# A whole half's reciprocals spread in one run of 64-row matmul pairs, with two normalises back to back, in a two-layer attention-interaction kernel

## The chip, the cores and the metric

The kernel runs on one NeuronCore of one Trainium2 chip. The metric is the device time of one launch in microseconds (us). The kernel before took 2636.58 us (median of 3 runs, 2636.28 to 2637.46). The engines are TensorE (PE in the rows; PEld is its weight load), VectorE (DVE), ScalarE (ACT), GpSimd (POOL), and SyncE (SP), which issues the DMAs.

## The reference

Two layers of the same form, with 512 batch entries b, 32 channels k, 40 fields f and 200 outputs per layer:

```python
for wq, wk, wv, cw in params:                 # two layers
    x0_wk = inputs * wk                       # (b, f, k), f = 40
    x0_wv = inputs * wv
    xi_wq = res * wq                          # (b, g, k), g = 40, then 200
    phi   = einsum('bfk,bgk->bkfg', x0_wk, xi_wq)
    alpha = softmax(phi, axis=2)              # over f
    x     = alpha * transpose(x0_wv, (0, 2, 1))[:, :, :, None]
    out   = einsum('bkc,cj->bjk', x.reshape(Bb, Kk, -1), cw[0])   # c = f * g, j = 200
    outs.append(out)
    res = out
return concatenate(outs, axis=1).sum(axis=-1)
```

phi is an outer product for each (b, k). The softmax of the second layer has 512 x 32 x 40 x 200 exponentials. The sum over k is taken before the second layer's last product, since that product is linear.

## The kernel before, in words

The rows (b, k) are cut into 128 tiles (TILES) of 128 rows, or 4 batch entries each. `body(t)` of each engine works on several tiles at once: the second layer of tile t, and the first layer of tile t + 3 and later. Each engine has its own program, written out by hand in its order, and the engines meet at semaphores. A loop (`Fori`) holds most of the bodies; those at the start and the end are unrolled.

For the second layer a tile is cut into two halves h of 4 units each (GU = 4). For each half:

- TensorE forms the arguments of the exponentials in ten chunks (`arg_chunk`, L360), each two bf16 matmuls into one of the three banks of psA. A chunk waits until ScalarE has read its bank.
- ScalarE takes the exponential of a chunk into E (`exps`, L589).
- `sums` (L376) adds E over the fields: 20 matmuls of a 32-column weight, whose outputs lie in the four 32-partition groups of psS, one for each unit.

When both halves are summed, VectorE forms the reciprocal (L843) and splits it in three bf16 parts that add up to it (`part_step`: L847, L849, L851 and L853, which finish steps 1 to 4; parts 0, 1, 2 are there after steps 1, 3, 4). Then, for each half again:

- `spread` (L388) brings the reciprocals to all 128 partitions of psB. It has six bf16 matmuls for each pair of units p: three parts, two units. Its weight bck picks the rows of one unit of r_part, out of all 128.
- `normalise` (L858) multiplies E of the pair of units by psB, on VectorE.
- `ksum` (L403, L408) multiplies by the values v_st and sums over k, into psZ. `z_copy` (L870) takes psZ to zS, from where DMAs write it to memory.

psB is one bank, so the spread of the second pair waits for the normalise of the first, and the four spreads and normalises of a tile take turns. psB has the bank's columns 0 to 399.

Between these stand the first layer's pieces for tile T = t + 3: `l0_transpose` (L422) in four rounds j of 4, 4, 1 and 4 transposes, alternately into the two banks of psM; `chunk_copy` (L600) takes each to y0T on ScalarE; and `l0_product` (L430) multiplies in 13 steps, in bank 0 of psM.

TensorE's body goes, for h = 0: chunks 0 to 2, sums of half 1 of tile t - 1, ksum of half 1 of tile t - 2, chunks 3 to 5, transposes 0 and 1, spread (0, 0), chunk 6, transpose 2, chunk 7, transpose 3, products, chunk 8, products, chunk 9, spread (0, 1), a product. For h = 1: chunks 0 to 2, l0_ksum, sums of half 0 of tile t, ksum of half 0 of tile t - 1, spread (1, 0), chunks 3 to 5, products, chunk 6, products, chunk 7, products, spread (1, 1), chunks 8 and 9, products. On VectorE the body goes: reciprocal and its parts, ks_copy, z_copy, normalise (0, 0) and (0, 1), small work of the first layer (L838 to L816), normalise (1, 0) and (1, 1), q_product.

After the loop a last stage transposes the summed E (L471) and multiplies it by the second layer's weights (L456), in 64 rounds.

Of the kernel before, what the change touches and what calls it, by code (L numbers as in the profile page):

```python
# [6 lines left out]
G = J  # L7
# [48 lines left out]

def pos(n):
    return not isinstance(n, int) or n > 0

# [5 lines left out]
def cin_kernel(nc, x_rows, x_units, w_rows, wv_units, cw0, cw1, ident_d, sum_f, bcast_k, sum_k, col_mask, diag_m, out):  # L65
# [3 lines left out]
    with ExitStack() as ctx:  # L69
# [60 lines left out]
        psB = pb("psB", [P, 512])  # L130
        psZ = pb("psZ", [P, 512])
        psM = pb("psM", [P, 2, 512])
# [218 lines left out]
        def _(pe):  # L351
# [17 lines left out]
            def sums(t, h, e):  # L369
                i = 2 * t + h  # L370
                pe.wait_ge(exp_done, (i + 1) * CHUNKS)
                if h == 0 and pos(t):
                    pe.wait_ge(part_step, 4 * t)
                for fa in range(FA):
                    for ul in range(GU):
                        mm = nc.tensor.matmul(psS[32 * ul:32 * ul + 32, 0:G], ones_f[:, h], E[:, e, fa, ul * G:(ul + 1) * G],  # L376
# [47 lines left out]

            def l0_product(T, c0, c1):
                pe.wait_ge(misc_used, MISC * T + (4 if c1 > 9 else 3))
                for i in range(c0, c1):
                    c = PRODUCT0[i]
                    n = min(CH0, C0 - c * CH0)
                    mm = nc.tensor.matmul(psM[:, 0, 0:J], y0T[0:n, c, :], cw0_sb[0:n, c, :], start=i == 0, stop=i == NCH0 - 1)  # L430
# [18 lines left out]
            def last_product(n, r):  # L449
# [5 lines left out]
                for c in range(4 * r, 4 * r + 4):  # L455
                    mm = nc.tensor.matmul(psA[:, n % 3, 0:J], y0T[0:CH1, (c % 8), :], big[0:CH1, c, :], start=c == 0, stop=c == NCH1 - 1)  # L456
                mm.then_inc(f_mm, 1)

            def last_round(n, r):
# [10 lines left out]
                for c in range(4 * r, 4 * r + 4):  # L470
                    mm = nc.tensor.transpose(psM[0:CH1, r % 2, (c % 4) * P:(c % 4 + 1) * P], zb[:, n % 2, c * CH1:(c + 1) * CH1], ident[:])  # L471
# [514 lines left out]
```

## Time and profile before

| | us |
|---|---|
| median of 3 runs | 2636.58 |
| profiled execution | 2634.68 |
| its span | 2632.9 |
| TensorE, matmuls busy | 2577.3 |
| TensorE, weight loads busy | 2183.6 |
| VectorE busy | 2078.5 |
| GpSimd busy | 2089.9 |
| ScalarE busy | 1763.0 |

The span is from the first to the last instruction of one execution that the hardware profiler took. Busy times are sums over the span, and engines work at the same time. Matmuls are pipelined: one lasts longer than the step to the next, so the step is read from the starts. An f32 matmul of the program stands in the trace as two records. A row of the timeline merges neighbouring instructions of one kind: its start, the time to the end of the last, the engine, the line, and how many. The ends of matmuls are modelled, and some records can be missing.

### The profile page before, as it was taken

To read this page: it belongs to the slowest core of one execution; us is meant where nothing else is said; L and a number is where in the kernel's file an instruction comes from. 1 tells how busy PE (TensorE), PEld (TensorE's weight loads), DVE (VectorE), ACT (ScalarE), POOL (GpSimd) and SP (SyncE) were. 2 spreads that over 40 slices of the span, in tenths; PEclk is the share of its full clock that TensorE was granted. 3 is DMA by queue.
4 is the path that set the end of the run, shared out by engine and by line. 5 is a ranking of instruction groups with operands and counts; after the bars stand their busy time and mean duration, and the time that the engine had idled before them with its cause. 6 is when DMAs were issued, how large, how long until landed. Compare 5 with 4: busy or idle time off the path is not lost.

```text
span 2632.9 us, 106198 instructions
## 1 busy us (share of the span) xinstructions
PE 2577.3 (98%) x35456; PEld 2183.6 (83%) x35456; DVE 2078.5 (79%) x2577; ACT 1763.0 (67%) x4097; POOL 2089.9 (79%) x1729
## 2 busy tenths in 40 slices
PE   4999999999999999999999999999999999999899
PEld 3888888888888888888888888888888888888699
DVE  6788888888888888888888888888888888888620
ACT  2767676776767676777767676777767676767522
POOL 7888888888888888888888888888888888888100
PEclk8999999999999999999999999999999999999999
DMA  3422222222222222222222222222222222223295
GB/s 131 123 57 59 59 56 60 53 64 51 60 58 58 58 58 60 52 64 52 60 56 59 58 56 59 54 63 50 62 56 58 58 58 59 54 62 92 59 234 106
DMA packets 420895, 178.20 MB, mean 68 GB/s; under 512 B 343152, under 2 KB 419952, under 8 KB 420080
## 3 DMA queue, kind: packets, MB, share of 16 engines
q1 hardware_dynamic: 420848, 177.55, 29.2%
q8 instruction: 32, 0.52, 0.1%
q14 instruction: 15, 0.12, 0.0%
HBM read 96.59 MB, written 80.77 MB: 67 GB/s over the span
## 4 chain that ended last, share of the span: by engine, by line
PE 96%; DVE 2%; POOL 1%; ACT 0%; issue 0%; DMA 0%; DVEq 0%; SPq 0%; POOLq 0%; ACTq 0%
PE psM L430 22%; PE psS L376 17%; PE psA L360 17%; PE psZ L403 13%; PE psB L388 11%; PE psM L422 7%; PE psA L456 3%; PE psZ L408 3%; PE psS L441 1%; PE psM L471 1%; DVE E L858 1%; POOL arg L709 0%; DVE psS L843 0%; DVE t L801 0%; DVE arg L821 0%
## 5 line engine op out<-in xcount | busy, mean ns | idle before, releaser
L589 ACT ACTIVATE E<-psA 128x400 f32<-128x400 f32 x2560 | 1168.5, 512 | 694.2 <-PE psA L360 694.0
L858 DVE TENSOR_TENSOR E<-E,psB 128x2000 f32<-128x2000 f32 x512 | 1138.3, 2223 | 253.6 <-PE psB L388 253.2
L430 PE MATMUL psM<-cw_sb,y0T 124*128 124x200 f32 (+1 forms) x3328 | 741.5, 343 | 0.0
L360 PE MATMUL psA<-q_st,a_diag 128*128 128x200 bf16 x5120 | 669.5, 250 | 7.9 <-ACT E L589 5.7
L360 PEld LDWEIGHTS psA<-q_st,a_diag 128*128 128x128 bf16 x5120 | 505.0, 118 | 91.4 <-issue 42.9
L430 PEld LDWEIGHTS psM<-cw_sb,y0T 124*128 124x128 f32 (+1 forms) x3328 | 532.5, 191 | 16.3
L376 PE MATMUL psS<-E,ones_f 128*32 128x200 f32 x10240 | 484.5, 334 | 0.8 <-ACT E L589 0.8
L737 POOL TENSOR_TENSOR arg<-arg,rec 128x1600 f32<-128x1600 f32 x124 | 357.4, 2882 | 155.6 <-DVE rec L816 155.6
L739 POOL TENSOR_TENSOR arg<-arg,s 128x1600 f32<-128x1600 f32 x124 | 452.4, 3648 | 9.7
L403 PE MATMUL psZ<-E,v_st 128*32 128x200 f32 x8192 | 393.3, 333 | 0.0
L376 PEld LDWEIGHTS psS<-E,ones_f 128*32 128x32 f32 x10240 | 307.6, 109 | 102.1 <-ACT E L589 1.0
L709 POOL TENSOR_TENSOR arg<-arg,m 128x1600 f32<-128x1600 f32 x128 | 370.4, 2894 | 21.7 <-POOL arg L705 19.8
L705 POOL TENSOR_TENSOR arg<-s 128x1600 f32<-128x1600 f32 x128 | 370.9, 2898 | 7.7 <-PE psM L422 7.5
L388 PE MATMUL psB<-r_part,bck 128*128 128x200 bf16 x3072 | 350.7, 250 | 8.2 <-DVE E L858 6.5
L403 PEld LDWEIGHTS psZ<-E,v_st 128*32 128x32 f32 x8192 | 264.9, 110 | 82.2 <-DVE E L858 1.0
L388 PEld LDWEIGHTS psB<-r_part,bck 128*128 128x128 bf16 x3072 | 257.7, 97 | 75.4 <-issue 41.2
L422 PE MATMUL psM<-ident,arg 128*124 128x128 f32 (+1 forms) x1664 | 249.6, 277 | 34.0 <-DVE arg L823 21.4
L843 DVE RECIPROCAL psS<-psS 128x200 f32<-128x200 f32 x128 | 181.4, 1417 | 118.1 <-PE psS L376 118.1
L600 ACT COPY y0T<-psM 124x512 f32<-124x512 f32 (+1 forms) x512 | 256.9, 530 | 9.9 <-PE psM L422 9.9
L688 POOL TENSOR_TENSOR v_st<-big,wv_mask 128x256 f32<-128x256 f32 (+1 forms) x512 | 221.8, 465 | 36.4 <-PE psZ L408 36.4
L810 DVE TENSOR_REDUCE sum<-arg 128x40 f32<-128x1600 f32 x128 | 231.8, 1811 | 9.3 <-ACT arg L594 9.2
L422 PEld LDWEIGHTS psM<-ident,arg 128*124 128x124 f32 (+1 forms) x1664 | 188.1, 141 | 36.5 <-issue 32.0
(49 smaller groups left out, 2019.5 us busy)
## 6 DMA issues: line engine op xcount, KB each, us to landing
q_st<-q_parts SPq DMA_DIRECT2D x256, 200.0 KB, 3.6
a_diag<-a_parts SPq DMA_DIRECT2D x2048, 3.8 KB
q_parts<-q_out SPq DMA_DIRECT2D x128, 250.0 KB, 2.0
E<-z_dram SPq DMA_DIRECT2D x64, 250.0 KB, 9.2
q_parts<-q_out SPq DMA_DIRECT2D x128, 100.0 KB, 2.0
z_dram<-zS SPq DMA_DIRECT2D x512, 25.0 KB, 1.5
out<-ks SPq DMA_DIRECT2D x512, 0.8 KB
z_dram<-zS SPq DMA_DIRECT2D x512, 12.5 KB, 1.4
```

The lines of the kernel that those rows point to most:

```text
L360: mm = nc.tensor.matmul(psA[:, bank, j * G:(j + 1) * G], a_diag[:, s, u, :, fa], q_st[:, s, u, :], start=True, stop=True)
L376: mm = nc.tensor.matmul(psS[32 * ul:32 * ul + 32, 0:G], ones_f[:, h], E[:, e, fa, ul * G:(ul + 1) * G], start=h == 0 and fa == 0, stop=h = ...
L388: mm = nc.tensor.matmul(psB[:, j * G:(j + 1) * G], bck[:, h, 2 * p + j, :], r_part[:, n, :], start=n == 0 and j == 0, stop=n == 2, skip_gr ...
L403: nc.tensor.matmul(psZ[32 * fa:32 * fa + 32, a * G:(a + 1) * G], v_st[:, s, unit(h, ul), fa, :], E[:, e, fa, ul * G:(ul + 1) * G], start=h ...
L422: mm = nc.tensor.transpose(psM[0:n, bank, (c - lo) * P:(c - lo + 1) * P], arg0[:, s_of[0], c * CH0:c * CH0 + n], ident[:])
L430: mm = nc.tensor.matmul(psM[:, 0, 0:J], y0T[0:n, c, :], cw0_sb[0:n, c, :], start=i == 0, stop=i == NCH0 - 1)
L589: nc.scalar.activation(E[:, e, c // 2, (c % 2) * 2 * G:(c % 2 + 1) * 2 * G], psA[:, ARG_BANK[c], 0:2 * G], ACT.Exp).then_inc(exp_done, 1)
L705: nc.gpsimd.tensor_tensor(a3, s0[:, s, 0].unsqueeze(2).to_broadcast((P, F, F)), s0[:, s, 1].unsqueeze(1).to_broadcast((P, F, F)), ALU.mult ...
L709: nc.gpsimd.tensor_tensor(a3, a3, m0[:].unsqueeze(2).to_broadcast((P, F, F)), ALU.subtract).then_inc(arg0_done, 1)
L737: nc.gpsimd.tensor_tensor(a3, a3, rec0[:].unsqueeze(2).to_broadcast((P, F, F)), ALU.mult).then_inc(norm0_done, 1)
L739: nc.gpsimd.tensor_tensor(a3, a3, s0[:, s, 2].unsqueeze(1).to_broadcast((P, F, F)), ALU.mult).then_inc(y0_done, 1)
L858: v.tensor_tensor(x, x, psB[:, 0:2 * G].unsqueeze(1).to_broadcast((P, FA, 2 * G)), ALU.mult).then_inc(norm_done, 1)
```

## The change

Six edits go together.

- psB becomes two banks. `spread` now does a whole half in one run of 12 matmuls. Each takes only 64 rows of the weight and of r_part: unit j = 0 of a pair has partitions 0 to 63, unit j = 1 partitions 64 to 127, and they write bank 0 and bank 1 of psB, all 128 partitions of it. The spread waits for step 4 of the parts before its first matmul, and its completion is counted once for each half.
- To make that possible, `sums` puts unit ul into the partition group `sum_tile(ul)`, that is 0, 2, 1, 3 for ul = 0 to 3, and bck follows.
- `normalise` (now L880) reads its 400 factors as 200 from each bank. The two normalises of a half wait for the same spread.
- Spread (0) stands where spread (0, 0) stood and spread (1) where spread (1, 0) stood; (0, 1) and (1, 1) are gone from their places. In the last tile spread (1) comes ahead of the ksum, as (1, 0) did.
- The bank for the second psB bank comes from psM, which is now one bank. The odd transpose rounds (j = 1, 3) go into psZ, the bank of ksum. So transpose 1 waits for the z_copy of tile t - 2, and ksum of half 0 waits for the fourth chunk_copy.
- `z_copy` moves from VectorE to ScalarE, behind chunks 0 to 2 and the first q_cast of h = 0, ahead of chunks 3 and 4 (for the last two tiles it stays on VectorE). The last stage transposes into banks 1 and 2 of psA, and its products take turns in bank 0 of psA and psM, with one round less of room.

```diff
-        psB = pb("psB", [P, 512])
+        psB = pb("psB", [P, 2, 512])
-        psM = pb("psM", [P, 2, 512])
+        psM = pb("psM", [P, 512])
+        turn = (psM, psZ)
...
-            def spread(t, h, p):
+            def spread(t, h):
                 i = 2 * t + h
-                if pos(2 * i + p):
-                    pe.wait_ge(norm_done, 2 * i + p)
-                for n in range(3):
-                    if h == 0 and p == 0:
-                        pe.wait_ge(part_step, 4 * t + (1, 3, 4)[n])
-                    for j in range(2):
-                        mm = nc.tensor.matmul(psB[:, j * G:(j + 1) * G], bck[:, h, 2 * p + j, :], r_part[:, n, :],
-                                              start=n == 0 and j == 0, stop=n == 2, skip_group_check=True)
+                if pos(i):
+                    pe.wait_ge(norm_done, 2 * i)
+                if h == 0:
+                    pe.wait_ge(part_step, 4 * t + 4)
+                for p in range(2):
+                    for n in range(3):
+                        for j in range(2):
+                            rows = slice(64 * j, 64 * j + 64)
+                            mm = nc.tensor.matmul(psB[:, j, p * G:(p + 1) * G], bck[rows, h, 2 * p + j, :], r_part[rows, n, :],
+                                                  start=n == 0 and p == 0, stop=n == 2, skip_group_check=True)
                 mm.then_inc(spread_done, 1)
...
+                    if live(t + 4):
+                        pe.wait_ge(misc_used, MISC * (t + 4) + 4)
...
+                if j == 1 and pos(T - 4):
+                    pe.wait_ge(z_copied, T - 4)
...
-                    mm = nc.tensor.transpose(psM[0:n, bank, (c - lo) * P:(c - lo + 1) * P], arg0[:, s_of[0], c * CH0:c * CH0 + n], ident[:])
+                    mm = nc.tensor.transpose(turn[bank][0:n, (c - lo) * P:(c - lo + 1) * P], arg0[:, s_of[0], c * CH0:c * CH0 + n], ident[:])
...
-                        if live(t - 1):
-                            spread(t - 1, 1, 1)
...
-                        if live(t - 1):
-                            spread(t - 1, 0, 1)
...
+            def z_copy(T, s):
+                act.wait_ge(z_done, 2 * T + 2)
+                if pos(T - 1):
+                    act.wait_ge(z_stored[s], 16 * Z_DMAS * (T // 2))
+                nc.scalar.copy(zS[:, s], psZ[:, 0:2 * G]).then_inc(z_copied, 1)
...
-                dve.wait_ge(spread_done, 2 * (2 * t + h) + p + 1)
+                dve.wait_ge(spread_done, 2 * t + h + 1)
                 x = E[:, e, :, p * 2 * G:(p + 1) * 2 * G]
-                v.tensor_tensor(x, x, psB[:, 0:2 * G].unsqueeze(1).to_broadcast((P, FA, 2 * G)), ALU.mult).then_inc(norm_done, 1)
+                x = x.rearrange("p f (j g) -> p f j g", j=2)
+                v.tensor_tensor(x, x, psB[:, :, p * G:(p + 1) * G].unsqueeze(1).to_broadcast((P, FA, 2, G)), ALU.mult).then_inc(norm_done, 1)
```

TensorE, the loop's h = 0, between the ksum and the sums; L360 is a chunk, L422 a transpose, L430 a product, L388 a spread. Before:

```order
192 L422 MATMUL psM<-ident,arg 124x128 x8
...
195 L388 MATMUL psB<-r_part,bck 128x200 x2
...
197 L388 MATMUL psB<-r_part,bck 128x200 x2
...
199 L388 MATMUL psB<-r_part,bck 128x200 x2
...
214 L360 MATMUL psA<-q_st,a_diag 128x200 x2
...
216 L388 MATMUL psB<-r_part,bck 128x200 x6
217 L430 MATMUL psM<-cw_sb,y0T 128x200
```

The same stretch now; L369 is a chunk, L439 a transpose, L447 a product, L401 the spread:

```order
191 L439 MATMUL psM<-ident,arg 124x128 x4
192 L439 MATMUL psZ<-ident,arg 124x128 x4
...
194 L396 ISA
195 L401 MATMUL psB<-r_part,bck 128x200 x12
...
210 L369 MATMUL psA<-q_st,a_diag 128x200 x2
211 L447 MATMUL psM<-cw_sb,y0T 128x200
```

The six matmuls behind chunk 9 have joined the six ahead of chunk 6, and the waits between the parts have become one ahead of all (the ISA row).

TensorE, the loop's h = 1, from the end of ksum (L408, now L423) to chunk 8. Before:

```order
227 L408 MATMUL psZ<-E,v_st 32x200 x4
...
229 L388 MATMUL psB<-r_part,bck 128x200 x6
...
243 L430 MATMUL psM<-cw_sb,y0T 128x200 x2
...
245 L388 MATMUL psB<-r_part,bck 128x200 x6
...
247 L360 MATMUL psA<-q_st,a_diag 128x200 x2
```

Now:

```order
222 L423 MATMUL psZ<-E,v_st 32x200 x4
...
224 L401 MATMUL psB<-r_part,bck 128x200 x12
...
237 L447 MATMUL psM<-cw_sb,y0T 128x200 x2
...
239 L369 MATMUL psA<-q_st,a_diag 128x200 x2
```

The second spread has moved from between the products and chunk 8 to right behind the ksum.

## Rows read from the trace of the kernel before

**Rows 1.** The page: the chain that ended last, by engine and by line.

```profile
PE 96%; DVE 2%; POOL 1%; ACT 0%; issue 0%; DMA 0%; DVEq 0%; SPq 0%; POOLq 0%; ACTq 0%
PE psM L430 22%; PE psS L376 17%; PE psA L360 17%; PE psZ L403 13%; PE psB L388 11%; PE psM L422 7%; PE psA L456 3%; PE psZ L408 3%; PE psS L441 1%; PE psM L471 1%; DVE E L858 1%; POOL arg L709 0%; DVE psS L843 0%; DVE t L801 0%; DVE arg L821 0%
```

**Rows 2.** Busy time in one stretch: TensorE, loads, VectorE, ScalarE, GpSimd; clock, DMA share.

```profile
1200.00:1300.00 100.00, 100.00 (x1399) 84.65 (x1392) 83.33 (x104) 69.49 (x162) 85.23 (x69) 1.00 0.26 60
```

**Rows 3.** Waits over the whole span: us in total, times, longest.

```profile
ACT E L589 <- PE psA L360: 694.0, 697, 3.6
DVE E L858 <- PE psB L388: 253.2, 263, 2.6
...
PEld psB L388 <- DVE E L858: 25.9, 68, 1.5
```

**Rows 4.** Timeline of TensorE, one tile: start us, us, engine, line, count.

```profile
1205.87 1.91 PE L376 MATMUL psS<-E,ones_f 128*32 128x200 f32 x40
1207.60 1.53 PE L403 MATMUL psZ<-E,v_st 128*32 128x200 f32 x32
1208.95 0.52 PE L408 MATMUL psZ<-E,v_st 128*32 128x200 f32 x8
1209.40 0.72 PE L360 MATMUL psA<-q_st,a_diag 128*128 128x200 bf16 x6
1209.96 1.04 PE L422 MATMUL psM<-ident,arg 128*124 128x128 f32 x8
1210.83 0.68 PE L388 MATMUL psB<-r_part,bck 128*128 128x200 bf16 x6
1211.35 0.34 PE L360 MATMUL psA<-q_st,a_diag 128*128 128x200 bf16 x2
...
1213.95 0.34 PE L360 MATMUL psA<-q_st,a_diag 128*128 128x200 bf16 x2
1214.12 0.68 PE L388 MATMUL psB<-r_part,bck 128*128 128x200 bf16 x6
1214.64 0.53 PE L430 MATMUL psM<-cw_sb,y0T 124*128 124x200 f32 x2
1215.00 0.68 PE L360 MATMUL psA<-q_st,a_diag 128*128 128x200 bf16 x6
...
1219.23 0.69 PE L388 MATMUL psB<-r_part,bck 128*128 128x200 bf16 x6
...
1222.88 0.69 PE L388 MATMUL psB<-r_part,bck 128*128 128x200 bf16 x6
...
1225.07 1.90 PE L376 MATMUL psS<-E,ones_f 128*32 128x200 f32 x40
```

**Rows 5.** Timeline of VectorE, the same tile.

```profile
1210.60 0.37 DVE L853 TENSOR_TENSOR r_part<-psS,r_part 128x200 bf16<-128x200 f32 x1
...
1211.07 0.57 DVE L870 COPY zS<-psZ 128x400 f32<-128x400 f32 x1
1211.56 2.23 DVE L858 TENSOR_TENSOR E<-E,psB 128x2000 f32<-128x2000 f32 x1
1214.84 2.24 DVE L858 TENSOR_TENSOR E<-E,psB 128x2000 f32<-128x2000 f32 x1 [1.05 <-PE psB L388]
```

**Rows 6.** Timeline of ScalarE, the same tile.

```profile
1209.82 0.90 ACT L589 ACTIVATE E<-psA 128x400 f32<-128x400 f32 x2 [1.93 <-PE psA L360]
1210.60 1.08 ACT L600 COPY y0T<-psM 124x512 f32<-124x512 f32 x2
...
1214.32 0.50 ACT L589 ACTIVATE E<-psA 128x400 f32<-128x400 f32 x1 [0.37 <-PE psA L360]
```

**Rows 7.** Weight loads of the spread and of a product: ns min/median/max.

```profile
L388 PEld LDWEIGHTS psB<-r_part,bck x3072: 95/98/100, 83.7 to 2516.4; 128*128 128x128 bf16 x192
...
L430 PEld LDWEIGHTS psM<-cw_sb,y0T x3328: 186/190/337, 24.7 to 2446.4; 124*128 124x128 f32 x180, 112*128 112x128 f32 x16
```

**Rows 8.** Timeline of the weight loads, 1219.20 to 1219.32.

```profile
1219.23 0.11 PEld L388 LDWEIGHTS psB<-r_part,bck 128*128 128x128 bf16 x2 [0.32 <-issue]
```

More of the change, by code:

```diff
@@ L54, in exp_first, with past, sum_tile @@
     return starts(t) and t != -2
+def past(t):
+    return isinstance(t, int) and t >= TILES
 def pos(n):
     return not isinstance(n, int) or n > 0
+def sum_tile(ul):
+    return 2 * (ul % 2) + ul // 2
 def unit(h, ul):
@@ L373, in sums @@
                     pe.wait_ge(part_step, 4 * t)
+                if h == 0 and not live(t + 2):
+                    pe.wait_ge(ks_copied, TILES)
                 for fa in range(FA):
                     for ul in range(GU):
-                        mm = nc.tensor.matmul(psS[32 * ul:32 * ul + 32, 0:G], ones_f[:, h], E[:, e, fa, ul * G:(ul + 1) * G],
+                        mm = nc.tensor.matmul(psS[32 * sum_tile(ul):32 * sum_tile(ul) + 32, 0:G], ones_f[:, h], E[:, e, fa, ul * G:(ul + 1) * G],
                                               start=h == 0 and fa == 0, stop=h == 1 and fa == FA - 1, skip_group_check=True)
                 mm.then_inc(sum_done, 1)
-            def spread(t, h, p):
+            def spread(t, h):
                 i = 2 * t + h
-                if pos(2 * i + p):
-                    pe.wait_ge(norm_done, 2 * i + p)
-                for n in range(3):
-                    if h == 0 and p == 0:
-                        pe.wait_ge(part_step, 4 * t + (1, 3, 4)[n])
-                    for j in range(2):
-                        mm = nc.tensor.matmul(psB[:, j * G:(j + 1) * G], bck[:, h, 2 * p + j, :], r_part[:, n, :],
-                                              start=n == 0 and j == 0, stop=n == 2, skip_group_check=True)
+                if pos(i):
[8 more added lines that the diff above has]
+                                                  start=n == 0 and p == 0, stop=n == 2, skip_group_check=True)
                 mm.then_inc(spread_done, 1)
@@ L429, in l0_product @@
                     n = min(CH0, C0 - c * CH0)
-                    mm = nc.tensor.matmul(psM[:, 0, 0:J], y0T[0:n, c, :], cw0_sb[0:n, c, :], start=i == 0, stop=i == NCH0 - 1)
+                    mm = nc.tensor.matmul(psM[:, 0:J], y0T[0:n, c, :], cw0_sb[0:n, c, :], start=i == 0, stop=i == NCH0 - 1)
                 if c1 == NCH0:
@@ L455, in last_product @@
                 for c in range(4 * r, 4 * r + 4):
-                    mm = nc.tensor.matmul(psA[:, n % 3, 0:J], y0T[0:CH1, (c % 8), :], big[0:CH1, c, :], start=c == 0, stop=c == NCH1 - 1)
+                    mm = nc.tensor.matmul((psA[:, 0] if n % 2 == 0 else psM)[:, 0:J], y0T[0:CH1, (c % 8), :], big[0:CH1, c, :], start=c == 0, stop=c == NCH1 - 1)
                 mm.then_inc(f_mm, 1)
@@ L470, in last_round @@
                 for c in range(4 * r, 4 * r + 4):
-                    mm = nc.tensor.transpose(psM[0:CH1, r % 2, (c % 4) * P:(c % 4 + 1) * P], zb[:, n % 2, c * CH1:(c + 1) * CH1], ident[:])
+                    mm = nc.tensor.transpose(psA[0:CH1, 1 + r % 2, (c % 4) * P:(c % 4 + 1) * P], zb[:, n % 2, c * CH1:(c + 1) * CH1], ident[:])
                 mm.then_inc(f_tr, 1)
-                if r == 0 and n > 2:
-                    pe.wait_ge(f_out, n - 2)
+                if r == 0 and n > 1:
+                    pe.wait_ge(f_out, n - 1)
                 if r:
@@ L525, in body @@
                         if live(t - 1):
-                            spread(t - 1, 0, 0)
+                            spread(t - 1, 0)
                         if ends(t):
@@ L552, in body @@
                         if ends(t):
-                            spread(t - 1, 1, 0)
+                            spread(t - 1, 1)
                             ksum(t - 1, 0, 1 - s, (e + 1) % 4)
@@ L557, in body @@
                             ksum(t - 1, 0, 1 - s, (e + 1) % 4)
-                            spread(t - 1, 1, 0)
+                            spread(t - 1, 1)
                         chunks(3, 4, 5)
@@ L599, in chunk_copy @@
                 n = min(CH0, C0 - lo * CH0)
-                nc.scalar.copy(y0T[0:n, lo:hi, :].rearrange("p c n -> p (c n)"), psM[0:n, bank, 0:(hi - lo) * P]).then_inc(misc_used, 1)
+                nc.scalar.copy(y0T[0:n, lo:hi, :].rearrange("p c n -> p (c n)"), turn[bank][0:n, 0:(hi - lo) * P]).then_inc(misc_used, 1)
             def out_copy(T):
@@ L605, in out_copy @@
                     act.wait_ge(ks_done, T)
-                nc.scalar.copy(o0[:], psM[:, 0, 0:J]).then_inc(misc_used, 1)
+                nc.scalar.copy(o0[:], psM[:, 0:J]).then_inc(misc_used, 1)
+            def z_copy(T, s):
[3 more added lines that the diff above has]
+                nc.scalar.copy(zS[:, s], psZ[:, 0:2 * G]).then_inc(z_copied, 1)
             def q_cast(T, s, step):
@@ L645, in body @@
                             q_cast(t + 2, s, 0)
+                        if live(t - 2) and not past(t):
+                            z_copy(t - 2, s)
                         chunks(3, 4)
@@ L675, in _ @@
                 nc.scalar.copy(y0T[0:CH1, 4 * (m % 2):4 * (m % 2) + 4, :].rearrange("p c n -> p (c n)"),
-                               psM[0:CH1, m % 2, :]).then_inc(f_cp, 1)
+                               psA[0:CH1, 1 + m % 2, :]).then_inc(f_cp, 1)
         @block.gpsimd
@@ L830, in q_product @@
                 dve.wait_ge(misc_used, MISC * T + 5)
[L831 removed]
+                v.tensor_tensor(qf[:, 0, :], psM[:, 0:J], w(4, G), ALU.mult).then_inc(q_steps, 1)
             def q_max(T):
@@ L845, in reciprocal @@
                 if pos(t):
-                    dve.wait_ge(spread_done, 4 * t)
+                    dve.wait_ge(spread_done, 2 * t)
                 v.tensor_copy(r_part[:, 0, :], rec).then_inc(part_step, 1)
@@ L877, in body @@
                     ks_copy(t + 1)
-                if live(t - 2):
+                if live(t - 2) and past(t):
                     z_copy(t - 2, s)
@@ L953 @@
         for ul in range(GU):
-            bcast_k[32 * ul + KK * h + p // FB, h, ul, p] = 1
+            bcast_k[32 * sum_tile(ul) + KK * h + p // FB, h, ul, p] = 1
     bcast_k = bcast_k.reshape(P, U * P)
```

3 lines of the change are left out of this document (1 added, 2 removed).

## The prediction, made before the changed kernel ran

> **What bounds the kernel now.** I read the chain of waits first. In [rows 1] the reader sees TensorE with 96% of the path that ended last, and the spread (L388) with 11% of it. The busy shares of a steady stretch come next [rows 2]: matmuls 100, GpSimd 85, VectorE 83, ScalarE 69, so nothing but TensorE is full, and its clock is granted whole. The waits say the same from the other side [rows 3]: ScalarE waits 694.0 us for chunks and VectorE 253.2 us for spreads, while the only sizeable wait on TensorE's side is the loads' 25.9 us for a normalise. Then the timeline of TensorE for one tile [rows 4]: the sums of two tiles start at 1205.87 and 1225.07, so a tile takes 19.20 us, and 128 of them are 2458 of the span's 2632.9 us. What a tile gains on TensorE is worth 128 times as much, as long as no other engine is late. What counts as slower or faster is 0.2%, or 5 us, on this kernel.
>
> **The spreads.** The run of six bf16 matmuls starts at 1210.83 and the next chunk at 1211.35 [rows 4]: 0.52 us, or 0.087 for each. A tile has four such runs: 2.08 us removed. What is added is two runs of 12 matmuls, in pairs whose halves use different rows of the array and different banks. What a pair takes isn't in the trace, since all spreads before use 128 rows. Its bounds: if the two run side by side, a pair takes as long as one, 0.087; if not, twice that, 0.174. The nearest row for work side by side is that of the sums: 40 records in 1.73 us (1205.87 to 1207.60), or 0.0433 each [rows 4]. Four records of 200 columns, each in its own quarter of the columns, thus take 0.173. A product's f32 record of 200 columns takes (1215.00 - 1214.64) / 2 = 0.18 alone [rows 4], so four side by side cost what one costs. I take 0.090 for a pair, near that end, with a little for the two loads that each pair now needs in the time of one. 12 pairs a tile: 1.08 us.
>
> Can the loads follow? A load of the spread takes 98 ns from start to end, one of as many f32 columns in the product 190 [rows 7], and two of the spread's loads start and end within 0.11 us [rows 8]. So two loads need at most 0.11 a pair. That is the second value for a pair, kept as a rival.
>
> Here the Trainium skill speaks against the change. The page "TensorE: Matmul & The Clock Gate", section "LDWEIGHTS (loading the stationary operand)", puts a load at its columns over 1.2 per ns, whatever the rows. By that, an estimate from the page's figure, 128 columns take 107 ns, a pair 213, and the 12 pairs would cost 2.56 us instead of 1.08, and the time would be 2740 (1.48 x 128 above the forecast). The trace disagrees: each of the six matmuls of a run has such a load, and the step is 87 ns. The same page's section "Weight-path perf modes" has a faster load for full 128-column weights that aren't f32, and 98 ns against 190 is what such a load would look like.
>
> **The changes of shape.** ksum uses 32-column weights, the chunks whole ones. Its last eight records start at 1208.95 and at 0.0433 each are issued by 1209.30; the next chunk starts at 1209.40 [rows 4]. Between shapes there is a gap of 0.10. I take this price for a change between 64-row pairs and whole ones too, which the trace doesn't show; bounds 0 (as between a whole spread and a whole chunk) and, an estimate, double. The spread behind the ksum of h = 1 already has one gap ahead and gets one behind: 0.10 more. The spread in h = 0 stands between transposes and chunk 6, which are whole: a gap on each side. "TensorEngine Tiling (Array Packing)", section "Key Properties" in the Trainium skill, says that a change of tiling mode, other than of the tile, drains the engine; the gap in rows 4 agrees, and no run yet shows it for row pairs.
>
> **The wait in h = 0.** The spread used to start on part 0 at 1210.83 and now waits for all three. L853 ends at 1210.60 + 0.37 = 1210.97 [rows 5], and a release takes some 0.05 (the spread's last record ends at 1210.83 + 0.68 = 1211.51, the normalise starts at 1211.56 [rows 4, 5]). So it starts at 1211.02, 0.19 late, and the gap of 0.10 ahead of it lies within this. Behind the waiting matmul stand chunk 6 and all later work. With the gap behind it: 0.29 in h = 0.
>
> **Waits that go.** Spread (1, 1) no longer waits for normalise (1, 0). The loads' 25.9 us over 128 tiles are 0.20 a tile [rows 3]; loads run ahead of matmuls, so the matmuls lose less. I take 0.10, bounds 0 and 0.20.
>
> **What is late next in h = 0.** With spread (0, 1) gone, the path from chunk 9 to chunk 2 of h = 1, which reads the bank of chunk 9's exponential, is shorter. Chunk 9 starts at 1213.95, its exponential at 1214.32 for 0.50 [rows 4, 6], and with 0.05 for the release chunk 2 can start 0.92 after chunk 9. TensorE has chunk 9 (0.17), the product (1214.64 to 1215.00, 0.36) and two chunks (0.35) in between: 0.88. So it waits 0.04, where it had 0.48 to spare.
>
> **z_copy on ScalarE.** ksum's last record ends at 1208.95 + 0.52 = 1209.47, so the copy of 400 columns starts near 1209.55. The nearest row is the exponential of as many columns: two in 0.78 (1209.82 to 1210.60 [rows 6]), or 0.39 each. Thus chunk 3's exponential starts at 1209.95, not 1209.82: 0.13 late. Chunk 6 waits for it and needs it at 1211.35 or later, a copy of a transpose round (0.48 each) is needed about as late as before plus the 0.29 above. This costs nothing; the cover is that the copy falls into ScalarE's wait of 1.93 us. If the cover is gone, at most 0.39 a tile. Transpose 1, now in psZ, waits for the copy: it would start at 1209.96 + half of 0.87 = 1210.40, and the copy is done at about 1210.05. The margin is 0.35. VectorE loses 0.50 us of work (L870, 1211.07 to 1211.56), which was just hidden and gains nothing by itself. ksum's new wait for the fourth chunk_copy and the order 0, 2, 1, 3 in sums change no time: that copy is over 2 us old, and each four records still use all four quarters.
>
> **VectorE and GpSimd.** The normalise of h = 0 can start at 1211.02 + 0.54 + 0.22 = 1211.78 and two take 4.46, to 1216.2; before, the second ended at 1214.84 + 2.24 = 1217.08 [rows 5]. ksum needs both at about 1217.2. VectorE's slack grows, and what it hands GpSimd comes 0.8 us earlier. GpSimd has 16.4 us of work a tile [rows 2], against a new tile of 18.5.
>
> **The sum.** 2.08 + 0.10 - 1.08 - 0.29 - 0.10 - 0.04 = 0.67 us a tile, 128 times: 86 us. From the profiled execution's 2634.7 that is 2549; the median before lies 1.9 above that execution, so 2551. The last stage is bound by TensorE as before and keeps its time; its banks change hands without a wait.
>
> **Rivals.**
> A. The loads limit a pair at 0.110 [rows 8]. For: each pair has two full loads. Against: 98 ns, when f32 takes 190. 12 x 0.020 = 0.24 less a tile: 0.43, 55 us, 2582.
> B. ScalarE becomes the bound of h = 0. For: the copy enters the busiest part of its order, and 0.04 is already short. Against: 0.37 of idle time ahead of chunk 9's exponential [rows 6]. It would eat h = 0's whole gain (1.04 - 0.54 - 0.29 - 0.04 = 0.17) and at most another 0.13: 0.67 - 0.30 = 0.37, 47 us, 2589.
> C. The gaps of row pairs cost nothing. Then 0.20 is back (the one within the wait stays) and with pairs at 0.087 another 0.04: 0.91, 116 us, 2520.
> D. Slower: the pairs don't run side by side, in the place of both spreads, at 0.174 a pair. For: no row shows rows of the array shared; both halves write the same partitions. Against: the sums' quarters do run side by side. 2.09 for the spreads: 0.67 - 1.01 = -0.34, 44 us slower, 2680. It turns to slower at a pair of 0.146.
> That the change doesn't do what it says I leave out: the order of TensorE shows runs of 12.
>
> **How the numbers follow.** Forecast 0.55, A 0.17, B 0.10, C 0.08, D 0.10. The forecast's own range, with gaps and waits at their bounds, is 2530 to 2570. The range 2520 to 2620 holds all but D and a part of what lies between. Slower by over 0.2% is D's 0.10; within 0.2% needs a pair near 0.146 (0.142 to 0.149), 0.02; faster 0.88.
>
> **What would show it.** The tile's step from sums to sums is 18.5. A spread of 12 matmuls takes 0.54 up to the next chunk's gap: 0.65 would be A, 1.04 D. The gap behind each spread is 0.10. The spread in h = 0 waits for L853's successor. In the waits, VectorE's 253.2 for spreads drops to less than half, since only the first normalise of each half waits, and "normalise" as a releaser of spread loads goes. ScalarE's z_copy stands ahead of chunk 3's exponential at about 0.13 us cost. The prediction is wrong if a pair takes more than 0.12, if TensorE waits over 0.15 a tile for ScalarE, or if a gap is over 0.2.

## The result and the profile after

The changed kernel takes 2548.89 us (median of 4 runs, 2548.07 to 2549.15) against 2636.91 for the kernel before beside it: a ratio of 0.9666, 95% interval 0.9654 to 0.9679. That is 88 us less, where 86 and a time of 2551 were forecast. Its profiled execution has a span of 2546.3 us, 86.6 less than before.

The page of the changed kernel: busy time with share of the span, and the chain by line.

```profile
PE 2491.9 (98%) x35456; PEld 2042.7 (80%) x35456; DVE 2045.9 (80%) x2451; ACT 1786.1 (70%) x4223; POOL 2101.8 (83%) x1729
...
PE psM L447 23%; PE psA L369 20%; PE psS L387 18%; PE psZ L418 13%; PE psB L401 6%; PE psZ L439 4%; PE psZ L423 3%; PE psM L439 3%; PE psM L473 2%; PE psA L473 1%; PE psS L458 1%; PE psA L488 1%; ACT E L602 0%; SPq L314 0%; POOL arg L730 0%; DMA arg<-z_dram 0%
```

As many matmuls as before, 35456, and TensorE still bounds the kernel; the spread, L401, has fallen from 11% of the chain to 6% [rows 1]. The chunks (L369) have risen from 17% to 20%. The page doesn't say why; a wait and some time lost behind the spreads are found below.

Busy time of the changed kernel in one steady stretch (TensorE, loads, VectorE, ScalarE, GpSimd), and its waits over the span:

```profile
1200.00:1300.00 100.00, 100.00 (x1472) 81.50 (x1471) 84.43 (x103) 73.24 (x176) 89.73 (x71) 1.00 0.26 58
```

```profile
ACT E L602 <- PE psA L369: 375.9, 565, 4.0
ACT zS L625 <- PE psZ L423: 237.0, 126, 2.8
...
DVE E L880 <- PE psB L401: 102.1, 146, 3.2
...
PEld psB L401 <- DVE r_part L874: 21.8, 119, 0.5
```

Beside [rows 2, 3]: GpSimd is at 90% but between 1000 and 1500 us no other engine has a wait that ends in it. VectorE's waits for spreads are down from 253.2 us to 102.1, with 146 entries for 512 normalises. ScalarE's wait behind ksum now ends in z_copy. The loads wait for a normalise only once, for 0.2 us; they wait for the last part of the reciprocals, L874.

TensorE, one tile of the changed kernel (start us, us, engine, line, count; two stretches of the timeline):

```profile
1206.48 0.52 PE L423 MATMUL psZ<-E,v_st 128*32 128x200 f32 x8
1206.94 0.71 PE L369 MATMUL psA<-q_st,a_diag 128*128 128x200 bf16 x6
...
1207.92 0.60 PE L439 MATMUL psZ<-ident,arg 128*124 128x128 f32 x4
1208.46 0.69 PE L401 MATMUL psB<-r_part,bck 64*128 64x200 bf16 x12
1209.09 0.37 PE L369 MATMUL psA<-q_st,a_diag 128*128 128x200 bf16 x2
1209.29 0.27 PE L439 MATMUL psM<-ident,arg 128*112 128x128 f32 x1
...
1209.57 0.60 PE L439 MATMUL psZ<-ident,arg 128*124 128x128 f32 x4
1210.05 0.94 PE L447 MATMUL psM<-cw_sb,y0T 124*128 124x200 f32 x4
1210.83 0.34 PE L369 MATMUL psA<-q_st,a_diag 128*128 128x200 bf16 x2
...
1212.24 0.77 PE L369 MATMUL psA<-q_st,a_diag 128*128 128x200 bf16 x6
1212.94 0.30 PE L458 MATMUL psS<-o,ones_k 128*32 128x50 f32 x8
...
1216.56 0.69 PE L401 MATMUL psB<-r_part,bck 64*128 64x200 bf16 x12
1217.18 0.71 PE L369 MATMUL psA<-q_st,a_diag 128*128 128x200 bf16 x6
1217.73 0.86 PE L447 MATMUL psM<-cw_sb,y0T 124*128 124x200 f32 x4
...
1221.84 1.91 PE L387 MATMUL psS<-E,ones_f 128*32 128x200 f32 x40
...
1258.72 1.91 PE L387 MATMUL psS<-E,ones_f 128*32 128x200 f32 x40
```

Twelve spread matmuls last from 1216.56 to the next chunk's 1217.18: 0.62, where six took 0.52 [rows 4]. Two tiles (1221.84 to 1258.72) take 36.88, or 18.44 each. For the same measure of the kernel before, the sums two tiles behind those of [rows 4] at 1205.87 start here:

```profile
1244.08 1.91 PE L376 MATMUL psS<-E,ones_f 128*32 128x200 f32 x40
```

That is 38.21 for two tiles, 19.10 each; the tile of 19.20 on which the forecast rested is the longer of a pair, since only one in two waited for the normalise ahead of spread (1, 1). The gain is 0.665 us a tile, and 128 of them are 85 of the 86.6 us.

VectorE and ScalarE of the changed kernel in the same tile:

```profile
1208.04 0.37 DVE L874 TENSOR_TENSOR r_part<-psS,r_part 128x200 bf16<-128x200 f32 x1
...
1209.19 4.39 DVE L880 TENSOR_TENSOR E<-E,psB 128x2000 f32<-128x2000 f32 x2 [0.67 <-PE psB L401]
```

```profile
1207.18 0.49 ACT L625 COPY zS<-psZ 128x400 f32<-128x400 f32 x1 [1.69 <-PE psZ L423]
1207.57 0.91 ACT L602 ACTIVATE E<-psA 128x400 f32<-128x400 f32 x2
```

The two normalises are now one row of 4.39 us with no wait inside [rows 5 for before]. z_copy falls into ScalarE's idle time, 0.39 us from its start to the exponential of chunk 3.

### The profile page after: what moved, and what is told of

Same layout as the page of the kernel before. It is cut to its first block, busy times and chain, and to the rows that moved or that the text cites. A ratio compares the mean times of both kernels' runs of the same rounds, so it can differ in the third digit from the quotient of the medians.

```text
span 2546.3 us, 105619 instructions
## 1 busy us (share of the span) xinstructions
PE 2491.9 (98%) x35456; PEld 2042.7 (80%) x35456; DVE 2045.9 (80%) x2451; ACT 1786.1 (70%) x4223; POOL 2101.8 (83%) x1729
## 4 chain that ended last, share of the span: by engine, by line
PE 95%; DVE 2%; POOL 1%; ACT 1%; SPq 1%; DMA 0%; issue 0%; DVEq 0%; POOLq 0%
PE psM L447 23%; PE psA L369 20%; PE psS L387 18%; PE psZ L418 13%; PE psB L401 6%; PE psZ L439 4%; PE psZ L423 3%; PE psM L439 3%; PE psM L473 2%; PE psA L473 1%; PE psS L458 1%; PE psA L488 1%; ACT E L602 0%; SPq L314 0%; POOL arg L730 0%; DMA arg<-z_dram 0%
## 5 line engine op out<-in xcount | busy, mean ns | idle before, releaser
L880 DVE TENSOR_TENSOR E<-E,psB 128x2000 f32<-128x2000 f32 x512 | 1119.6, 2228 | 104.1 <-PE psB L401 102.1
L447 PE MATMUL psM<-cw_sb,y0T 124*128 124x200 f32 (+1 forms) x3328 | 741.3, 343 | 0.0
L369 PE MATMUL psA<-q_st,a_diag 128*128 128x200 bf16 x5120 | 689.1, 253 | 9.9 <-ACT E L602 7.5
L369 PEld LDWEIGHTS psA<-q_st,a_diag 128*128 128x128 bf16 x5120 | 495.1, 120 | 155.7 <-issue 84.3
L447 PEld LDWEIGHTS psM<-cw_sb,y0T 124*128 124x128 f32 (+1 forms) x3328 | 532.7, 191 | 14.1
L709 POOL TENSOR_TENSOR v_st<-big,wv_mask 128x256 f32<-128x256 f32 (+1 forms) x512 | 229.3, 479 | 34.5 <-PE psZ L423 34.5
L625 ACT COPY zS<-psZ 128x400 f32<-128x400 f32 x126 | 62.0, 492 | 237.0 <-PE psZ L423 237.0
L607 ACT ACTIVATE arg<-arg 128x1600 f32<-128x1600 f32 x128 | 196.1, 1532 | 14.6 <-POOL arg L730 14.6
L752 POOL TENSOR_TENSOR q_out<-qf,q_out 128x200 bf16<-128x200 f32 x128 | 73.6, 575 | 151.7 <-ACT q_out L641 151.7
L401 PE MATMUL psB<-r_part,bck 64*128 64x200 bf16 x3072 | 176.4, 248 | 4.7 <-DVE r_part L874 4.5
L401 PEld LDWEIGHTS psB<-r_part,bck 64*128 64x128 bf16 x3072 | 117.3, 94 | 69.2 <-issue 47.1
```

The costliest lines, as they stand in the source:

```text
L369: mm = nc.tensor.matmul(psA[:, bank, j * G:(j + 1) * G], a_diag[:, s, u, :, fa], q_st[:, s, u, :], start=True, stop=True)
L401: mm = nc.tensor.matmul(psB[:, j, p * G:(p + 1) * G], bck[rows, h, 2 * p + j, :], r_part[rows, n, :], start=n == 0 and p == 0, stop=n == 2 ...
L447: mm = nc.tensor.matmul(psM[:, 0:J], y0T[0:n, c, :], cw0_sb[0:n, c, :], start=i == 0, stop=i == NCH0 - 1)
L880: v.tensor_tensor(x, x, psB[:, :, p * G:(p + 1) * G].unsqueeze(1).to_broadcast((P, FA, 2, G)), ALU.mult).then_inc(norm_done, 1)
```

## The experiments

Two questions. Is the gain the 64-row pairs, or the arrangement around them (e1, e2, e8)? And what did the rest of the change cost: the gaps between shapes (e6, e7), z_copy (e3, e4, e9), and the waits on ScalarE (e5, e10)? Ratios are to the kernel before, run on the same chip in turns.

### e1: whole rows

```diff
-                            rows = slice(64 * j, 64 * j + 64)
+                            rows = slice(0, P)
```

> The changed kernel with one edit: each spread matmul takes all 128 rows of its weight and of r_part again, 12 in a run, everything else as changed. Theory (the gain is the 64-row pairs side by side): a run takes 12 x 0.087 = 1.04 us instead of 0.52, twice a tile, and the three gaps of 0.10 between shapes go, of which the one ahead of the h = 0 spread is partly the wait for the last part: 1.04 - 0.20 to 0.30 = 0.74 to 0.84 us a tile more, 95 to 108 us over 128 tiles: 2644 to 2657, about the kernel before. Rival (the gain is the arrangement: two normalises on one spread, one wait fewer): the time stays below 2600.

Measured: 2630.61 us, ratio 0.9977 (0.9967 to 0.9987). TensorE of e1:

```profile
1210.11 1.20 PE L401 MATMUL psB<-r_part,bck 128*128 128x200 bf16 x12
1211.15 0.33 PE L369 MATMUL psA<-q_st,a_diag 128*128 128x200 bf16 x2
...
1211.61 0.60 PE L439 MATMUL psZ<-ident,arg 128*124 128x128 f32 x4
1212.04 0.86 PE L447 MATMUL psM<-cw_sb,y0T 124*128 124x200 f32 x4
1212.74 0.34 PE L369 MATMUL psA<-q_st,a_diag 128*128 128x200 bf16 x2
```

A run of 12 takes 1.04 to the next chunk instead of 0.63. The 64-row pairs are worth 82 of the 88 us, and the arrangement without them 6. The rival falls. The loss was smaller than either end of my 95 to 108. The rows show why: e1's first product starts at 1212.04, when the transposes are issued (1211.61 + 4 x 0.109), and its four records take 0.70. In the changed kernel the product starts 0.05 behind them (1210.05 against 1209.57 + 0.44) and takes 0.78. The changed kernel loses 0.13 there, to a wait for a chunk_copy and to the loads that it holds up: they start with the matmuls, at 1210.05, where those of the next products start 0.09 ahead of theirs (1210.92 against 1211.01). In e1 TensorE comes later and loses nothing.

### e2 and e8: which rows may follow which

e2 swaps the loops over n and j, so that three matmuls of rows 0 to 63 are followed by three of rows 64 to 127:

```diff
-                    for n in range(3):
-                        for j in range(2):
+                    for j in range(2):
+                        for n in range(3):
```

> The changed kernel with the 64-row matmuls of a pair of units in another order: three of rows 0 to 63, then three of rows 64 to 127, so that neighbours mostly share their rows. The shapes and the gaps between them stay. Theory (neighbours on different rows run side by side, in program order): only the last of each three meets the first of the next, 9 steps of 0.087 instead of 6, 0.26 us more for a run, 0.52 for a tile, 67 us: 2616. Rival 1 (nothing runs side by side in this order): 12 steps, 1.04 more a tile, 133 us: 2682. Rival 2 (64 rows are faster by themselves, in any order): 2549. With e1 it also gives the price of the gaps.

Measured: 2549.36 us, ratio 0.9670 (0.9654 to 0.9686), the changed kernel's time. My theory of e2 falls, and with it the picture that only neighbours in the program run side by side. TensorE of e2, one spread whole, and then what of it overlaps a tenth of a microsecond at its start:

```profile
1217.43 0.69 PE L401 MATMUL psB<-r_part,bck 64*128 64x200 bf16 x12
1218.06 0.71 PE L369 MATMUL psA<-q_st,a_diag 128*128 128x200 bf16 x6
```

```profile
1217.43 0.27 PE L401 MATMUL psB<-r_part,bck 64*128 64x200 bf16 x2
```

12 in 0.63 again, and two matmuls begin at once, although the second in the program uses the first's rows. To the nanosecond, the two of each pair start 3 ns apart in the changed kernel and 10 ns apart in e2 (medians of 256 spreads in each), and the pairs follow at steps of 86 ns in both. Either half the rows take half the time by themselves, or the two halves of the rows run ahead of each other. e8 tells these apart; it puts all 12 on rows 0 to 63, and leaves out the reciprocals of the other units:

```diff
-                            rows = slice(64 * j, 64 * j + 64)
+                            rows = slice(0, 64)
```

> The changed kernel with all 12 matmuls of a spread on rows 0 to 63 of their weight and of r_part (the reciprocals of the units in rows 64 to 127 are left out, so that bank 1 of psB holds zeros). Shapes, counts, banks and gaps stay. e2 stood at the changed kernel's time although neighbours shared their rows, so two accounts are left. Theory (each half of the rows takes its matmuls in order, and the halves run beside each other, however the program mixes them): on one half of the rows 12 steps of 0.087 follow one another, 0.52 us more for a run, 1.04 a tile, 133 us: 2682. Rival (a 64-row matmul takes half a step by itself): 2549.

Measured: 2662.19 us, ratio 1.0098 (1.0083 to 1.0114), 113 us above the changed kernel. TensorE of e8:

```profile
1205.05 1.20 PE L401 MATMUL psB<-r_part,bck 64*128 64x200 bf16 x12
1206.18 0.37 PE L369 MATMUL psA<-q_st,a_diag 128*128 128x200 bf16 x2
```

12 on the same rows take 1.13, 12 steps of 0.087 and a gap. So a 64-row matmul is not faster by itself; two on different rows run side by side. e2 and e8 together say that each half of the rows takes its matmuls in its own order, and may start one before matmuls of the other half that the program has ahead of it. Which record in e2 belongs to which half the trace doesn't name; this is inferred from the times. The 10 ns fit it: the partner stands three places on in the program instead of one, at some 3 ns a place. The theory asked for 133 us and 113 came: 0.885 a tile, which is 1.02 for the runs (2 x 0.51) less the 0.13 at the first product, which goes as in e1.

e1 and e8 also give the price of leaving the 64-row shape. Both do 12 steps of 0.087 in a spread; e1, with whole rows, takes 1.04 to the next chunk and e8 1.13, and what stands behind the spreads is slower in e8 besides (six chunks 0.55 against 0.51). e8 is 31.6 us longer, or 0.123 for each of two spreads a tile.

### e6 and e7: the gap between shapes

e6 moves the spread of h = 1 between chunks, which adds one change of shape; e7 moves that of h = 0 behind chunk 6, away from the last part of the reciprocals.

```diff
                             ksum(t - 1, 0, 1 - s, (e + 1) % 4)
-                            spread(t - 1, 1)
                         chunks(3, 4, 5)
+                        if live(t - 1) and not ends(t):
+                            spread(t - 1, 1)
```

> The changed kernel with the spread of h = 1 behind chunks 3 to 5 instead of right behind ksum. It now has whole matmuls on both sides, so a tile has one change of shape more: whole after ksum, then 64-row pairs, then whole. Theory (each change costs a gap of 0.10, and the first whole matmuls behind it another 0.04, as read in e1 against the changed kernel): 0.10 to 0.14 a tile, 13 to 18 us: 2562 to 2567. Rival (a change between 64-row pairs and whole ones is cheap, and what stands behind the spread is the latency of its own end): 2549 within 4.

Measured: 2568.94 us, ratio 0.9742 (0.9728 to 0.9755), 20.0 us or 0.157 a tile above the changed kernel. TensorE of e6:

```profile
1208.17 0.71 PE L369 MATMUL psA<-q_st,a_diag 128*128 128x200 bf16 x6
1208.82 0.69 PE L401 MATMUL psB<-r_part,bck 64*128 64x200 bf16 x12
1209.43 0.94 PE L447 MATMUL psM<-cw_sb,y0T 124*128 124x200 f32 x4
1210.21 0.34 PE L369 MATMUL psA<-q_st,a_diag 128*128 128x200 bf16 x2
```

Six chunk matmuls are issued by 1208.17 + 0.54 = 1208.71, and the spread starts 0.11 later. Behind it 0.61 pass to the product, and that takes 0.78 for four, 0.08 more than without a gap ahead (where a chunk follows the spread, it loses 0.04). So a change costs 0.10 and its return something more; the rival falls. The 20.0 us lie 2 above the upper end of what was expected, since the product loses 0.08 behind the gap where 0.04 was taken.

e7's edit, ahead of and behind chunk 6:

```diff
-                        if live(t - 1):
+                        if ends(t):
                             spread(t - 1, 0)
-                        if ends(t):
                             first_rounds(2)
                         chunks(6)
+                        if live(t - 1) and not ends(t):
+                            spread(t - 1, 0)
```

> The changed kernel with the spread of h = 0 behind chunk 6 instead of ahead of it, so that the last part of the reciprocals, which comes at 1208.41 where the transposes end at 1208.36, is no longer close. Theory (the 0.10 ahead of the spread is the gap between shapes, and the wait for the part lies within it): the gap stays, 2549 within 4. Rival (the 0.10 is the wait): it goes, 13 us, 2536.

Measured: 2547.85 us, ratio 0.9661 (0.9648 to 0.9674), 1 us from the changed kernel. TensorE of e7:

```profile
1208.82 0.34 PE L369 MATMUL psA<-q_st,a_diag 128*128 128x200 bf16 x2
1209.08 0.69 PE L401 MATMUL psB<-r_part,bck 64*128 64x200 bf16 x12
```

The spread starts 0.26 behind the chunk, 0.17 for its two matmuls and 0.09 of gap, where no part is waited for. So the change of shape alone would give the 0.10 ahead of the spread in the changed kernel. The wait for the part alone would give it too: e1's spread, whole like the transposes ahead of it, starts at 1210.11, 0.10 behind their last (1209.57 + 0.44 = 1210.01) and 0.05 behind the end of its L874 (1209.69 + 0.37 = 1210.06). In the changed kernel the two run at the same time, and taking one away gains nothing.

### e3, e4 and e9: z_copy

e3 is the changed kernel with z_copy back on VectorE (in the diff ScalarE's body stands first, then VectorE's):

```diff
-                        if live(t - 2) and not past(t):
+                        if False:
...
-                if live(t - 2) and past(t):
+                if live(t - 2):
```

> The changed kernel with z_copy left on VectorE, behind the reciprocal and ks_copy, where the kernel before had it. Theory (transpose 1 goes to psZ and waits for the copy): VectorE is free for the copy at about 1208.5 in the tile that was read, it ends at 1209.1, and transpose 1 then starts 1.15 us later than its 1207.92; the gap ahead of the spread stays. 1.1 us a tile, 140 us: 2690. Rival (TensorE does not feel it, since the normalise was late anyway): within 5 us of 2549.

Measured: 2681.91 us, ratio 1.0171 (1.0154 to 1.0188). TensorE of e3, where the transposes into psZ start in the changed kernel right behind those into psM:

```profile
1214.35 0.60 PE L439 MATMUL psM<-ident,arg 128*124 128x128 f32 x4
1215.92 0.65 PE L439 MATMUL psZ<-ident,arg 128*124 128x128 f32 x4 [0.97 <-DVE zS L892]
```

They start 1.13 late (1215.92 against 1214.35 + 0.44). The kernel is 133 us above the changed one, where 140 was expected: the first product no longer waits, as in e1 (1218.05 against 1217.61 + 0.44). The move to ScalarE thus belongs to the change: with psZ shared and the copy behind the reciprocal, the pairs' gain would be lost and more.

e4 is the kernel before with that move alone:

> The kernel before with one part of the change alone: z_copy on ScalarE, behind chunks 0 to 2 and the first q_cast, ahead of chunk 3's exponential. Theory: VectorE's copy was hidden, and ScalarE's chain behind it comes 0.13 us later; the first product of a tile starts 0.06 behind the last transpose there and waits for a chunk_copy, so up to 0.13 a tile shows: 0 to 17 us slower, 2637 to 2654, most likely 10. Rival 1 (taking work off VectorE is part of the gain): faster by over 5 us. Rival 2 (ScalarE's wait covers all): no change.

Its edit is the `z_copy` of ScalarE in the change's diff, the call behind `q_cast(t + 2, s, 0)`, and VectorE's call for the last two tiles only. Measured: 2662.46 us, ratio 1.0098 (1.0081 to 1.0115), 25.6 us slower: more than the 17 I had as the upper end. TensorE of e4, from chunk 7:

```profile
1206.23 0.34 PE L364 MATMUL psA<-q_st,a_diag 128*128 128x200 bf16 x2
1206.56 0.66 PE L426 MATMUL psM<-ident,arg 128*124 128x128 f32 x4
1207.12 0.94 PE L434 MATMUL psM<-cw_sb,y0T 124*128 124x200 f32 x4
```

The chunk's two matmuls need 0.17, but the fourth transposes start 0.33 after it; and 0.56 pass to the product, not 0.49. Both wait for chunk_copies, 0.16 and 0.07. I had counted one such wait, and took ScalarE to be 0.13 later; it is 0.22 later, as is worked out below for the changed kernel. (z_copy stands in ScalarE's h = 0, behind that half's q_cast, and not in h = 1 as the text on the change has it.)

e9 has z_copy in the same kernel behind chunk 9's exponential:

```diff
-                        if live(t - 2) and not past(t):
-                            z_copy(t - 2, s)
                         chunks(3, 4)
...
                         chunks(8, 9)
+                        if live(t - 2) and not past(t):
+                            z_copy(t - 2, s)
```

> The kernel before with z_copy on ScalarE as in e4, which was 25.6 us slower, but behind chunk 9's exponential of h = 0 instead of ahead of chunk 3's. Theory (e4 lost because the copy pushes the exponentials and the chunk_copies for which TensorE's transposes and products wait): behind chunk 9 only the first layer's exponential and chunks 0 to 2 of h = 1 come later, which nothing needs before the next ksum ends. Back to 2637 within 5. Rival (a copy out of PSUM on ScalarE, or a later zS, costs wherever it stands): 2655 to 2665.

Measured: 2635.85 us, ratio 0.9996 (0.9987 to 1.0005): no difference. What e4 lost is the place in ScalarE's order, ahead of the copies for which TensorE waits, and not the copy itself. It also says that taking 0.5 us a tile from VectorE gains nothing here.

### e5 and e10: the waits for ScalarE in h = 0

e5 is the changed kernel with chunk 9 ahead of products:

```diff
-                        chunks(8)
+                        chunks(8, 9)
                         if live(T):
                             l0_product(T, 2, 4)
-                        chunks(9)
```

> The changed kernel with chunk 9 of h = 0 right behind chunk 8, ahead of the two products that stood between them. Nothing else moves. Theory (chunk 2 of h = 1 waits for chunk 9's exponential: the six chunk matmuls, 1212.24 to 1212.94, take 0.70, where they take 0.61 with no wait): the exponential starts 0.7 earlier, the 0.09 goes: 11 us, 2538. Rival 1 (ScalarE's chain as a whole sets h = 0, so the wait only moves): 2549 within 3. Rival 2 (chunk 9 itself now waits for chunk 5's exponential): slower by up to 10.

Measured: 2535.01 us, ratio 0.9612 (0.9599 to 0.9625), 13.9 us below the changed kernel. TensorE of e5, chunks 0 to 2 of h = 1 and what follows:

```profile
1206.29 0.68 PE L369 MATMUL psA<-q_st,a_diag 128*128 128x200 bf16 x6
1206.90 0.29 PE L458 MATMUL psS<-o,ones_k 128*32 128x50 f32 x8
```

0.61 from chunk 0 to l0_ksum, as in [rows 4] from 1215.00 on, and not the 0.70 of the changed kernel (1212.24 to 1212.94). Theory holds. It gave 11 us; most of the other 3 is that the two product records ahead of chunk 0, which took 0.36 by themselves (1211.88 to 1212.24), now follow four others, and the six take 1.04 (1205.25 to 1206.29).

e10 adds to e5 the fix for the first product (TensorE's body first, then ScalarE's):

```diff
-                        chunks(6)
                         if live(T):
                             l0_transpose(T, 2)
-                        chunks(7)
+                        chunks(6, 7)
...
-                        chunks(5)
                         if live(T):
                             chunk_copy(T, 2)
-                        chunks(6, 7)
+                        chunks(5, 6, 7)
```

> e5 with transpose 2 right behind the spread of h = 0, ahead of chunk 6, and on ScalarE the small copy of it ahead of chunk 5's exponential. Theory (the first product waits for that copy: in e5 it starts at 1222.45 where the last transpose is issued by 1222.40, and its first four records take 0.78 instead of 0.70, since their loads wait too): the copy ends 0.3 earlier, 0.13 a tile goes, 16 us: 2519. Rival 1 (the wait moves to chunk 9, whose bank chunk 5's exponential now frees 0.15 later, or to the fourth transposes): 2530 to 2535. Rival 2 (the 0.08 is what products take behind transposes): 0.05 a tile, 2529.

Measured: 2518.70 us, ratio 0.9551 (0.9538 to 0.9564), 16.3 us below e5 and 30 below the changed kernel. TensorE of e10:

```profile
1213.41 0.60 PE L439 MATMUL psZ<-ident,arg 128*124 128x128 f32 x4
1213.85 0.84 PE L447 MATMUL psM<-cw_sb,y0T 124*128 124x200 f32 x4
1214.53 0.51 PE L369 MATMUL psA<-q_st,a_diag 128*128 128x200 bf16 x4
```

The product starts right at 1213.41 + 0.44 and takes 0.68. Both rivals fall. e10 beats both kernels.

## Why the prediction was right, and where its terms were off

The main mechanism was right: two 64-row matmuls side by side, in runs, against whole ones one by one. The time came within 2 us of the forecast, and the average tile gained 0.665 against 0.67. That closeness is luck in part, since several terms were off by 0.03 to 0.09 and cancelled:

- **A pair at 0.090.** It is 0.087: twelve take 0.52 and then the gap, so 1.04 a tile and not 1.08. Two matmuls on different rows cost what one costs, which e1 and e8 show from both sides. Rivals A and D fall. The loads keep up: here are the loads of one spread in the changed kernel and their times (min, median, max in ns).

```profile
1216.55 0.46 PEld L401 LDWEIGHTS psB<-r_part,bck 64*128 64x128 bf16 x12 [0.32 <-issue]
```

```profile
L401 PEld LDWEIGHTS psB<-r_part,bck x3072: 92/94/96, 84.2 to 2424.9; 64*128 64x128 bf16 x192
```

- **The loads, continued.** One load lasts 94 ns, but the two of a pair start 3 ns apart and run at the same time, so that twelve take 0.46 us, though each fills 128 columns. The Trainium skill's formula ("TensorE: Matmul & The Clock Gate", section "LDWEIGHTS (loading the stationary operand)") would give 107 ns for one. This trace disagrees for such bf16 weights, 94 ns here and a whole one at every step of 87 ns before, and the measurement decides. The 213 ns of a pair, which the prediction worked out from it, also took the two loads one after the other.
- **The gaps.** 0.10 for a change of shape held (e6, e7). I missed the part behind it: the first whole chunks after a spread take 0.20 for two (1209.09 to 1209.29) where 0.17 was the rule, and 0.55 for six instead of 0.51. The term of 0.10 for leaving should have been 0.13 to 0.14, twice a tile (0.123 by e8 against e1). Rival C falls.
- **The wait for the last part.** 0.19 was forecast, 0.10 measured. L874 starts at 1208.04, 1.10 after chunk 3; in [rows 4, 5] L853 starts 1.20 after it. So the parts came 0.1 earlier relative to TensorE, and the gap covered the wait, as e7 shows. The two traces show where VectorE's chain got shorter: the first part (L847, now L868) started 0.12 behind the end of the reciprocal (1209.39 against 1207.85 + 1.42) and now starts 0.03 behind it (1206.83 against 1205.38 + 1.42). Two waits stand ahead of it. Before, the cast itself carried the wait for the spreads, and the one for the reciprocal was an instruction of its own ahead of it; now it is the other way round. What turned them round is not shown.
- **Chunk 2's wait.** 0.04 was forecast and 0.09 came. The mechanism and the release were right: chunk 9's exponential ends at 1212.59 and chunk 2's first matmul starts at 1212.64, a release of 0.05. The matmul ahead of it started at 1212.51, so without the wait it could have started at 1212.59: the wait itself is 0.05. The rest is lost behind the wait, as behind a gap: the next matmul starts 0.12 later (1212.76) and not 0.087. TensorE thus loses more than the stop itself: 0.03 to 0.04 at a chunk, 0.08 at a product.
- **Waits that go.** 0.10 was taken for the wait ahead of spread (1, 1). By [rows 4], the run ahead of it belongs to a tile of 19.20 and the average is 19.10, so about 0.07 a tile.
- **z_copy costs nothing.** This step failed, and the number hid it. Its size was off: I had the exponentials and copies 0.13 later, but z_copy starts 0.70 behind the start of ksum's last group (1207.18 against 1206.48), and chunk 3's exponential 1.09 behind it, where before it was 0.87 (1209.82 against 1208.95 in [rows 4, 6]): 0.22 later. In the kernel before, this alone costs 0.20 a tile (e4). In the changed kernel TensorE is later too: its fourth transposes are issued 3.53 behind the start of that group (1210.01), where it was 3.29 (1212.24). One of the two waits of e4 is gone, and the other, at the first product, is as large (0.13) as it was before the change. But without z_copy it should have gone as well. The product waits for the copy of the third transposes; here is this copy in the changed kernel, and then in e1 behind its transposes:

```profile
1209.69 0.31 ACT L613 COPY y0T<-psM 112x128 f32<-112x128 f32 x1
```

```profile
1211.33 0.27 PE L439 MATMUL psM<-ident,arg 128*112 128x128 f32 x1
...
1211.63 0.27 ACT L613 COPY y0T<-psM 112x128 f32<-112x128 f32 x1
```

- **z_copy, continued.** In e1, where nothing is lost at the product, the copy starts 0.30 behind its transposes. In the changed kernel it starts 0.40 behind them (1209.69 against 1209.29), as ScalarE is busy until then: 0.10 too late, less than the 0.22 that z_copy puts ahead of it. So z_copy costs up to 0.13 a tile, an estimate from these rows. The sum came out all the same, by luck: it also left out that the gaps, by making TensorE later, would have hidden this wait of 0.13. No run shows it directly. That the wait was real time e10 shows: 16.3 us.

The sum with the measured terms: 2.08 + 0.07 - 1.04 - 0.10 - 0.13 - 0.14 - 0.09 = 0.65 a tile, for 0.665 measured. Rival B was half there: TensorE does wait for ScalarE in h = 0 of the changed kernel, 0.09 and 0.13 a tile, and more than the 0.15 that I had named as the point where the prediction would be wrong. But 0.13 of it stood in the kernel before too, and so is not in the sum.

## What to carry to other kernels

Where a matmul's weight uses half of the rows or fewer, put two such on different halves of the rows and into different banks: they cost what one costs, in turns or in threes, as long as both halves have work. Whether the two banks are needed wasn't tried. Pay for it with few, long runs, since each change of shape costs 0.10 us and a little behind it; a run next to work that has another shape anyway saves one of the two. When TensorE bounds, look at the step between neighbouring rows, not at idle time: the waits worth 30 us here stand in no list of waits for its matmuls, only as 0.70 where 0.61 was usual and 0.78 where 0.70 was.

## What of the hardware was not expected

- Three matmuls on one half of the rows followed by three on the other run as fast as in alternation (2549.36 against 2548.89), while twelve on one half take 1.13 instead of 0.62. The halves are not held to the program's order over three matmuls. How far they may run ahead wasn't tried.
- Loads of 128 bf16 columns for the two halves of the rows run at the same time: two start 3 ns apart and last 94 ns each, and the next two follow at the step of 86 ns.
- A stop of TensorE costs more than its length: behind a gap or a wait, the first whole bf16 matmul takes 0.12 to the next and not 0.087, and four records of a product take 0.78 and not 0.70.
- The busy share of TensorE stays at 100.00 in a stretch with waits of 0.22 us a tile in it, since the modelled ends of the matmuls cover them.
